# Mixture of experts, two layers per tile: hidden activations computed already transposed, and both weight parts in one product

## The chip, the cores and the metric

One Trainium2 chip, of which the kernel uses one core. The time is device time in microseconds (us) of one execution, as a median over runs. The engines are TensorE (PE: matmuls; its weight loads are shown as PEld and its sequencer's own instructions as PEldq), VectorE (DVE), ScalarE (ACT), GpSimd (POOL) and SyncE (SP); they run their own instructions in order and wait for each other through semaphores.

## What is computed

A linear cross-attention layer and, on its output, a mixture of experts: each of the 2048 tokens goes through two of eight experts. Only the second half matters here:

```python
gate_logits = einsum('bsd,ed->bse', x, gate_w)
top_v, top_i = top_k(gate_logits, 2)
gates = softmax(top_v)
combine = sum(one_hot(top_i, 8) * gates[..., None], axis=-2)
out = zeros_like(x)
for e in range(8):
    h = relu(einsum('bsd,fd->bsf', x, w1[e]))     # 256 -> 1024
    y = einsum('bsf,df->bsd', h, w2[e])           # 1024 -> 256
    out = out + combine[..., e, None] * y
return x_in + out
```

x here is the layer-normed token row; x_in is the row before that norm.

## The kernel before

The core runs a first pass over the context, two passes over the tokens (attention, then output projection, norm and gate), a stretch that sorts the 4096 pairs of token and expert into tiles, and then the expert loop, `pass4`. In parallel with the first stages the weights of the experts are loaded, scaled and split into two f16 parts, high and low, so that an fp32 product becomes three f16 products (high by high, high by low, low by high; `products`). The parts of an expert's w1 or w2 lie in `w_sb`, 2048 high values per partition and then 2048 low ones (`split`).

The expert loop has 39 tiles (`ST`) of 128 slots, each tile of one expert, whose number is read into a register from `exp_i` (`expert`, a `value_load`). Every operand address in `w_sb` depends on that register. Steps 2 to 35 are a hardware loop of two steps a turn, the others are written out. `par` is the parity of a tile and picks one of two buffers.

What happens to a tile j, by engine:

- POOL, `gather`: copies the column of row numbers (L917), then gathers 128 rows of normed tokens (both f16 parts, 512 values) from `x2_rows` in HBM by an indirect DMA (L919).
- PE, `rows_T`: four f16 transposes of 128x128 into PSUM (L458). DVE, `rows_out`: copies them to `gT_sb` (L1265).
- PE, `layer1`: h of 128 slots by 1024, in two PSUM banks of 512 columns; 12 products with 512 columns each, slots as the stationary operand, w1 streaming (L613 to L615).
- ACT: relu of each half into `hidden_sb`, in fp32 (L818).
- PE, `step4`: transposes the eight 128x128 blocks of `hidden_sb` in fp32 (L458). ACT casts them to the high part of `hT_sb` (L824), DVE takes the difference as the low part (L1272).
- PE, layer 2 in `step4`: 24 products of 256 columns, blocks of `hT_sb` stationary, w2 streaming (L613 to L615).
- ACT, `gated`: scales y by the slot's gate into `y_sb` (L832). POOL: copies row numbers (L929) and adds y to the rows of `out` in HBM by an indirect accumulating DMA (L931).

The order of work is written by hand, per engine. PE's step j is: transposes of h of tile j, layer 1 of tile j+1, `rows_T` of tile j+2, layer 2 of tile j. POOL's step j is: gather of tile j+3, then the scatter-add of tile j, which waits until the scatter of tile j-1 has landed and y of tile j is there. ACT's step j is: relu of tile j, the casts of tile j, then `gated` of tile j-1. DVE's is: the low parts of tile j, then `rows_out` of tile j+2.

Of the kernel before, what the change touches and what calls it, by code (L numbers as in the profile page):

```python
# [29 lines left out]
F32 = mybir.dt.float32  # L30
# [65 lines left out]
def build(nc, xq, xr, ctxT, maskT, wq, wkv, wd, gamma, beta, gbT, bd, gw, w1, w2, consts, out):  # L96
    x2_rows = nc.dram_tensor("x2_rows", [N + P, 2 * D], F16).ap()

    with ExitStack() as stack:
# [133 lines left out]
        def lent(a, n, dt=F16):  # L233
# [3 lines left out]
        hT_sb, xg_sb, gT_sb, y_sb = lent(0, 2), lent(8, 1), lent(10, 1), lent(12, 1, F32)  # L237
        hidden_sb = x_sb[:, 4:8, :].rearrange("p a b -> p (a b)")
# [10 lines left out]
        h_ps, hT_ps, gT_ps, y_ps = bank[0:2], bank[2:4], bank[4][:, :].bitcast(F16), bank[5:7]  # L249
# [54 lines left out]
        relu_done, hTps_done = sem("relu_done"), sem("hTps_done")  # L304
        hhi_done, hlo_done, yps_done, y_done, added, grow_first = (
            sem(n) for n in ("hhi_done", "hlo_done", "yps_done", "y_done", "added", "grow_first"))
# [31 lines left out]
        def split(k):  # L338

            both = w_sb[:, col(k)].rearrange("p a n -> p (a n)").bitcast(F16)  # L340
            return both[:, 0:UNIT], both[:, UNIT:2 * UNIT]

# [112 lines left out]
        def _(pe):  # L455
# [148 lines left out]
            def expert(j, layer):  # L604

                e = pe.value_load(exp_i[0:1, col(j)], min_val=0, max_val=E - 1)
                return split(layer * E + e)

            def products(dst, parts, first, last):


                (s_hi, s_lo), (m_hi, m_lo) = parts
                nc.tensor.matmul(dst, s_hi, m_hi, start=first, stop=False)  # L613
                nc.tensor.matmul(dst, s_hi, m_lo, start=False, stop=False)  # L614
                return nc.tensor.matmul(dst, s_lo, m_hi, start=False, stop=last)  # L615

            def layer1(j, par):

                w = expert(j, 0)
                wait(pe, gT_done, j + 1)  # L620
                for half in range(2):
                    wait(pe, relu_done, (j - 1) * 2 + half + 1)
                    for c in range(DC):
                        last = products(h_ps[half][:, :],
                                        ([gT_sb[:, par, (i * DC + c) * P:(i * DC + c + 1) * P] for i in range(2)],
                                         [part[:, c * F + half * 512:c * F + (half + 1) * 512] for part in w]),
                                        c == 0, c == DC - 1)
# [687 lines left out]
```

## Time and profile before

| | us |
|---|---|
| median of 3 runs | 537.62 (537.39 to 537.95) |
| the profiled execution | 536.28 |
| its span, first to last instruction | 534.0 |
| PE busy in the span | 419.9 (79%) |
| DVE, ACT, POOL busy | 268.3, 256.3, 229.4 |

The rows further down come from the profiled execution, with times from the start of its span. In them a matmul's busy time is modelled with its way through the array, so that consecutive ones overlap; the distance between starts is the pace. The page's second part cuts the span into 40 slices; in those from about 280 us to 520 us PE stands at 9 tenths or more, and its granted clock (PEclk, a share of the full 2.4 GHz) at 9 or more. In the stages ahead of that, PE is busy for 5 to 7 tenths of most slices and the granted clock changes between its two levels.

### The profile page before, as it was taken

Reading aid. Unit: us, or ns where it says so; the run is one execution under the profiler, and the core shown is the slowest. Engines: PE = TensorE matmul, PEld = TensorE weight load, DVE = VectorE, ACT = ScalarE, POOL = GpSimd, SP = SyncE. Lnnn points to the kernel's source line nnn. Section 1 sums busy time; section 2 is a strip of 40 time slices with the busy share of each in tenths; the row PEclk is TensorE's granted clock in tenths of the full one; section 3 lists DMA queues with packets and bytes.
Section 4 is the critical chain, followed back from the end, with each engine's and each line's share of the span. In section 5 each row is a group of like instructions: output and inputs, shape, how many; then the busy total and the mean of one; then the engine's idle time right before and its main releaser. Section 6 shows DMA issues by size and latency. Waiting matters only on the chain. (4 is left out here: it accounts for less than half of the span.)

```text
span 534.0 us, 10383 instructions
## 1 busy us (share of the span) xinstructions
PE 419.9 (79%) x2568; PEld 284.7 (53%) x2569; DVE 268.3 (50%) x779; ACT 256.3 (48%) x499; POOL 229.4 (43%) x281
## 2 busy tenths in 40 slices
PE   6686456777669777761179999999999999999990
PEld 2343234554435544341137777777777777777770
DVE  2798769889817589879812222232222222232220
ACT  1576635566766667565024334444443334444430
POOL 0444628666314344313423454444554444444531
PEclk9899758888979798555579999999999999999996
DMA  7788920011471111600011222222222222222211
GB/s 195 242 264 274 346 89 1 1 39 39 136 260 50 60 59 59 223 25 0 4 37 21 43 46 40 48 41 39 39 39 40 44 44 41 48 39 39 39 22 20
DMA packets 22580, 41.84 MB, mean 78 GB/s; under 512 B 3393, under 2 KB 17090, under 8 KB 21410
## 3 DMA queue, kind: packets, MB, share of 16 engines
q1 hardware_dynamic: 12770, 23.01, 13.0%
q0 software_dynamic: 7488, 10.23, 12.0%
q10 hardware_dynamic: 2304, 8.39, 5.0%
q8 instruction: 8, 0.13, 0.1%
q14 instruction: 10, 0.08, 0.0%
HBM read 29.95 MB, written 9.57 MB: 74 GB/s over the span
## 5 line engine op out<-in xcount | busy, mean ns | idle before, releaser
L613 PE MATMUL bank<-w_sb,x_sb 128*128 x468 | 145.0, 310 | 1.8 <-ACT x_sb L832 1.2
L614 PE MATMUL bank<-w_sb,x_sb 128*128 x468 | 145.0, 310 | 0.0
L615 PE MATMUL bank<-w_sb,x_sb 128*128 x468 | 145.0, 310 | 0.0
L1272 DVE TENSOR_TENSOR x_sb<-bank,x_sb 128x512 f16<-128x512 f32 x78 | 50.4, 687 | 130.8 <-ACT x_sb L824 130.8
L931 POOL DMA_INDIRECT out<-x_sb,row_sb x39 | 62.4, 1599 | 91.9 <-ACT x_sb L832 91.2
L824 ACT CAST x_sb<-bank 128x512 f16<-128x512 f32 x78 | 42.0, 588 | 100.7 <-PE bank L458 100.7
L818 ACT ACTIVATE x_sb<-bank 128x512 f32<-128x512 f32 x78 | 46.6, 597 | 60.3 <-PE bank L615 60.3
L615 PEld LDWEIGHTS bank<-w_sb,x_sb 128*128 128x128 f16 x468 | 45.9, 98 | 22.3 <-issue 0.7
L613 PEld LDWEIGHTS bank<-w_sb,x_sb 128*128 128x128 f16 x468 | 45.9, 98 | 20.1 <-issue 3.4
L614 PEld LDWEIGHTS bank<-w_sb,x_sb 128*128 128x128 f16 x468 | 45.8, 98 | 18.1 <-issue 0.8
L919 POOL DMA_INDIRECT x_sb<-x_rows,grow_sb x39 | 39.5, 1014 | 31.0 <-POOL grow_sb L917 31.0
L1265 DVE COPY x_sb<-bank 128x512 f16<-128x512 f16 x39 | 16.6, 425 | 54.5 <-PE bank L458 54.5
L470 PE MATMUL bank<-ident 128*128 128x512 f16 x126 | 42.8, 460 | 0.0
L458 PE MATMUL bank<-c_sb,x_sb 128*128 128x128 f32 x312 | 40.7, 273 | 0.3 <-ACT x_sb L818 0.3
L481 PE MATMUL bank<-wkv_sb,x_sb 128*128 128x512 f32 x64 | 33.3, 655 | 4.7 <-DMA x_sb<-in_ctxT 4.7
L458 PEld LDWEIGHTS bank<-c_sb,x_sb 128*128 128x128 f32 x312 | 35.3, 140 | 1.1 <-ACT x_sb L818 0.5
L518 PE MATMUL bank<-wq_sb,work 128*128 128x256 f32 x64 | 22.2, 479 | 13.8 <-ACT work L659 12.8
L458 PE MATMUL bank<-c_sb,work 128*128 128x128 f32 x96 | 22.4, 321 | 13.5 <-POOL work L890 5.0
L917 POOL COPY grow_sb<-work 128x1 uint32 (+1 forms) x39 | 27.5, 704 | 6.1 <-DVE work L1248 5.4
L979 DVE SCALAR_TENSOR_TENSOR w_sb<-w_sb,w_scale 128x1024 f16<-128x1024 f32 (+1 forms) x20 | 28.2, 1411 | 3.3 <-issue 3.0
L895 POOL TENSOR_TENSOR work<-work,gamma_sb 128x256 f32<-128x256 f32 x16 | 12.9, 803 | 37.2 <-ACT work L659 37.2
L846 POOL TENSOR_TENSOR work<-work,gamma_sb 128x256 f32<-128x256 f32 x16 | 11.6, 727 | 38.5 <-ACT work L659 38.5
(164 smaller groups left out, 703.1 us busy)
## 6 DMA issues: line engine op xcount, KB each, us to landing
w_sb<-in_w ACTq DMA_DIRECT2D x16, 512.0 KB, 4.7
w_sb<-in_w SPq DMA_DIRECT2D x8, 1024.0 KB, 6.9
x_sb<-in_ctxT SPq DMA_DIRECT2D x16, 128.0 KB, 3.5
w_sb<-in_xq SPq DMA_DIRECT2D x4, 512.0 KB, 6.0
x_sb<-in_xr SPq DMA_DIRECT2D x1, 2048.0 KB, 8.4
w_sb<-w_sb SPq DMA_DIRECT2D x16, 128.0 KB, 2.4
out<-wkv_sb SPq DMA_DIRECT2D x16, 128.0 KB, 1.7
x_rows<-vgb_sb SPq DMA_DIRECT2D x16, 128.0 KB, 1.8
```

The lines of the kernel that those rows point to most:

```text
L458: last = nc.tensor.transpose(dst[:, c * P:(c + 1) * P], src[:, c * P:(c + 1) * P], eye)
L470: nc.tensor.matmul(ps[:, :], ident16[:, :], ident16[:, :].unsqueeze(1).to_broadcast([P, 4, P]), start=True, stop=True)
L481: last = nc.tensor.matmul(kv_ps[u][:, :], ctx_sb[:, u, c, :], wkv_sb[:, c, :], start=(c == 0), stop=(c == DC - 1))
L613: nc.tensor.matmul(dst, s_hi, m_hi, start=first, stop=False)
L614: nc.tensor.matmul(dst, s_hi, m_lo, start=False, stop=False)
L615: return nc.tensor.matmul(dst, s_lo, m_hi, start=False, stop=last)
L818: nc.scalar.activation(hidden_sb[:, half * 512:(half + 1) * 512], h_ps[half][:, :], ACT.Relu).then_inc(relu_done, 1)
L824: nc.scalar.copy(hT_sb[:, 0, half * 512:(half + 1) * 512], hT_ps[half][:, :]).then_inc(hhi_done, 1)
L919: nc.gpsimd.indirect_dma_start(out=xg_sb[:, par], out_offset=None, in_=x2_rows, in_offset=bass.IndirectOffsetOnAxis(ap=grow_sb[:, par], ax ...
L931: nc.gpsimd.indirect_dma_start(out=out, out_offset=bass.IndirectOffsetOnAxis(ap=row_sb[:, par], axis=0), in_=y_sb[:, par], in_offset=None, ...
L979: nc.vector.scalar_tensor_tensor(lo[:, a:b], unit(k)[:, a:b], w_scale[:, col(k)], hi[:, a:b], ALU.mult, ALU.subtract).then_inc(wlo_done, 1)
L1272: nc.vector.tensor_tensor(hT_sb[:, 1, a:b], hT_ps[half][:, :], hT_sb[:, 0, a:b], ALU.subtract).then_inc(hlo_done, 1)
```

## The change

Layer 1 is turned round: blocks of 128 columns of w1 are now the stationary operand and the gathered rows stream, so that h comes out transposed, 128 hidden units by 128 slots, in 48 products of 128 columns. `hidden_sb` and the eight fp32 transposes of a step go. ACT's relu writes the high part of `hT_sb` at once; DVE takes max(h, 0) minus the high part as the low part. There are two `hT_sb` and two pairs of PSUM banks for h, by parity.

The parts of w2 now lie in turns of 256 columns, high and low (`split2`). Layer 2 multiplies the high part of a block of h with both at once, 512 columns, into a whole PSUM bank, and the low part of h with the high part of w2, 256 columns, into the first half. y is the sum of the bank's halves: ACT scales the first half, and DVE adds the scaled second half.

PE's step j is now: `rows_T` of tile j+2, the expert numbers of tiles j and j+1, and then, for each of the eight blocks f, layer 2 of tile j and layer 1 of tile j+1.

```diff
+            def layer1(j, par, w, f):
+                dst = hT_ps[par][f // 4][:, f % 4 * P:(f % 4 + 1) * P]
+                if f % 4 == 0 and live(j - 2, ST):
+                    wait(pe, hlo_done, (j - 2) * 2 + f // 4 + 1)
+                for c in range(DC):
+                    at = c * F + f * P
+                    w_hi, w_lo = (part[:, at:at + P] for part in w)
+                    g_hi, g_lo = (gT_sb[:, par, (i * DC + c) * P:(i * DC + c + 1) * P] for i in range(2))
+                    nc.tensor.matmul(dst, w_hi, g_hi, start=(c == 0), stop=False)
+                    nc.tensor.matmul(dst, w_hi, g_lo, start=False, stop=False)
+                    last = nc.tensor.matmul(dst, w_lo, g_hi, start=False, stop=(c == DC - 1))
+                if f % 4 == 3:
                     last.then_inc(hps_done, 1)
+            def layer2(j, par, w, f):
+                if f % 4 == 0:
+                    wait(pe, hlo_done, j * 2 + f // 4 + 1)
+                h_hi, h_lo = (hT_sb[par][:, part, f * P:(f + 1) * P] for part in range(2))
+                nc.tensor.matmul(y_ps[par][:, :], h_hi, w[:, f * 2 * D:(f + 1) * 2 * D], start=(f == 0), stop=False)
+                last = nc.tensor.matmul(y_ps[par][:, 0:D], h_lo, w[:, f * 2 * D:f * 2 * D + D], start=False, stop=(f == FC - 1))
+                if f == FC - 1:
+                    last.then_inc(yps_done, 1)
             def step4(j, par):
-                for half in range(2):
-                    wait(pe, relu_done, j * 2 + half + 1)
-                    if live(j - 1, ST):
-                        wait(pe, hlo_done, (j - 1) * 2 + half + 1)
-                    transpose(hT_ps[half], hidden_sb[:, half * 512:(half + 1) * 512], 4, hTps_done)
-                if live(j + 1, ST):
-                    layer1(j + 1, 1 - par)
                 if live(j + 2, ST):
                     rows_T(j + 2, par)
-                w = expert(j, 1)
+                w2_of = pairs_of(E + expert(j))
+                if live(j + 1, ST):
+                    w1_of = split(expert(j + 1))
+                    wait(pe, gT_done, j + 2)
                 wait(pe, y_done, j - 1)
-                for c in range(FC):
-                    if c % 4 == 0:
-                        wait(pe, hlo_done, j * 2 + c // 4 + 1)
-                    last = products(y_ps[par][:, 0:D],
-                                    ([hT_sb[:, part, c * P:(c + 1) * P] for part in range(2)],
-                                     [part[:, c * D:(c + 1) * D] for part in w]), c == 0, c == FC - 1)
-                last.then_inc(yps_done, 1)
+                for f in range(FC):
+                    layer2(j, par, w2_of, f)
+                    if live(j + 1, ST):
+                        layer1(j + 1, 1 - par, w1_of, f)
...
             def step4(j, par):            # ACT
+                if live(j - 1, ST):
+                    wait(act, yps_done, j - 1)
                 for half in range(2):
                     wait(act, hps_done, j * 2 + half + 1)
-                    if live(j - 1, ST):
-                        wait(act, hTps_done, (j - 1) * 2 + half + 1)
-                    nc.scalar.activation(hidden_sb[:, half * 512:(half + 1) * 512], h_ps[half][:, :], ACT.Relu).then_inc(relu_done, 1)
-                for half in range(2):
-                    wait(act, hTps_done, j * 2 + half + 1)
-                    if live(j - 1, ST):
-                        wait(act, yps_done, j)
-                    nc.scalar.copy(hT_sb[:, 0, half * 512:(half + 1) * 512], hT_ps[half][:, :]).then_inc(hhi_done, 1)
+                    nc.scalar.activation(hT_sb[par][:, 0, half * 512:(half + 1) * 512], hT_ps[par][half][:, :],
+                                         ACT.Relu).then_inc(hhi_done, 1)
                 if live(j - 1, ST):
                     gated(j - 1, 1 - par)
-                nc.scalar.mul(y_sb[:, par], y_ps[par][:, 0:D], slot_gate[:, col(j)]).then_inc(y_done, 1)
+                nc.scalar.mul(y_sb[:, par], y_ps[par][:, 0:D], slot_gate[:, col(j)]).then_inc(ylead_done, 1)
...
                     wait(dve, hhi_done, j * 2 + half + 1)
-                    nc.vector.tensor_tensor(hT_sb[:, 1, a:b], hT_ps[half][:, :], hT_sb[:, 0, a:b], ALU.subtract).then_inc(hlo_done, 1)
+                    nc.vector.scalar_tensor_tensor(hT_sb[par][:, 1, a:b], hT_ps[par][half][:, :], 0.0, hT_sb[par][:, 0, a:b],
+                                                   ALU.max, ALU.subtract).then_inc(hlo_done, 1)
+                if live(j - 1, ST):
+                    gated(j - 1, 1 - par)
                 if live(j + 2, ST):
                     rows_out(j + 2, par)
+            def gated(j, par):            # DVE
+                wait(dve, ylead_done, j + 1)
+                nc.vector.scalar_tensor_tensor(y_sb[:, par], y_ps[par][:, D:], slot_gate[:, col(j)], y_sb[:, par],
+                                               ALU.mult, ALU.add).then_inc(y_done, 1)
```

On PE, in the hardware loop of the kernel before, the row transposes and the start of layer 2 behind them stand so (`ident` is the f16 identity, `work` holds the expert numbers, an ISA row is a register instruction, here one that forms an address or a count):

```order
L314 ISA
L458 MATMUL bank<-ident,x_sb 128x128 [waits gT_done,gathered0]
L458 MATMUL bank<-ident,x_sb 128x128 x3
L606 ISA
L606 TENSOR_LOAD work
L606 ISA x2
L613 ISA [waits hlo_done,y_done]
L613 MATMUL bank<-w_sb,x_sb 128x256
L614 ISA
L614 MATMUL bank<-w_sb,x_sb 128x256
L615 MATMUL bank<-w_sb,x_sb 128x256
```

Layer 1 of the next tile stands ahead of these rows, and one expert number is read at each layer. In the changed kernel a step of the same loop begins so:

```order
L470 MATMUL bank<-ident,x_sb 128x128 [waits gT_done,gathered0]
L470 MATMUL bank<-ident,x_sb 128x128 x3
L618 ISA
L618 TENSOR_LOAD work
L618 ISA x3
L618 TENSOR_LOAD work
L618 ISA x2
L313 REGISTER_ALU [waits gT_done]
L313 ISA [waits y_done]
L640 ISA [waits hlo_done]
L640 MATMUL bank<-w_sb,x_sb 128x512
L641 MATMUL bank<-w_sb,x_sb 128x256
```

The row transposes and both reads of an expert number now stand ahead of every product of the step. Behind them, one of the step's eight blocks on PE, layer 2 (L640, L641) and then layer 1 (L629 to L631):

```order
L640 ISA
L640 MATMUL bank<-w_sb,x_sb 128x512
L641 MATMUL bank<-w_sb,x_sb 128x256
L629 ISA
L629 MATMUL bank<-x_sb,w_sb 128x128
L630 MATMUL bank<-x_sb,w_sb 128x128
L631 ISA
L631 MATMUL bank<-x_sb,w_sb 128x128
L629 ISA
L629 MATMUL bank<-x_sb,w_sb 128x128
L630 MATMUL bank<-x_sb,w_sb 128x128
L631 ISA
```

The last product of the block, L631, follows. Before, three products shared two ISA rows; here eight share five. On POOL nothing moved; a step of the changed kernel, the gather (L931, L933) ahead of the scatter-add (L943, L945):

```order
L931 ISA [waits gTps_done]
L931 COPY grow_sb<-work 128x1
L933 DMA x_sb<-x_rows,grow_sb 128x512 [waits grow_done,consts_in]
L313 REGISTER_ALU
L943 ISA [waits added]
L943 COPY row_sb<-work 128x1
L945 DMA out<-x_sb,row_sb 2176x256 [waits y_done,row_done,consts_in]
```

These are L917 to L931 of the kernel before, in the same order.

## Rows read from the trace of the kernel before

**Rows 1.** The page: span, and busy time of PE with its matmuls.

```profile
span 534.0 us, 10383 instructions
PE 419.9 (79%) x2568; PEld 284.7 (53%) x2569; DVE 268.3 (50%) x779; ACT 256.3 (48%) x499; POOL 229.4 (43%) x281
```

**Rows 2.** Windows, two steps: length, busy us per engine, PEclk, DMA share, GB/s.

```profile
400.00:412.60 12.60, 12.60 (x98) 9.21 (x97) 3.42 (x6) 5.27 (x11) 5.97 (x9) 1.00 0.26 42
```

**Rows 3.** Timeline, PE: start, length, engine, line, operation, tiles, count.

```profile
402.42 1.04 PE L458 MATMUL bank<-c_sb,x_sb 128*128 128x128 f32 x8
...
403.29 0.38 PE L613 MATMUL bank<-w_sb,x_sb 128*128 x1
...
405.88 0.39 PE L458 MATMUL bank<-ident,x_sb 128*128 128x128 f16 x4
...
406.10 0.27 PE L613 MATMUL bank<-w_sb,x_sb 128*128 x1
...
412.19 0.39 PE L458 MATMUL bank<-ident,x_sb 128*128 128x128 f16 x4
```

**Rows 4.** Timeline, DVE and ACT in the same step; in brackets idle time before.

```profile
403.67 1.29 DVE L1272 TENSOR_TENSOR x_sb<-bank,x_sb 128x512 f16<-128x512 f32 x2 [3.25 <-ACT x_sb L824]
...
404.01 0.49 ACT L832 ACTIVATE x_sb<-bank,work 128x256 f32<-128x256 f32 x1
...
406.08 0.60 ACT L818 ACTIVATE x_sb<-bank 128x512 f32<-128x512 f32 x1 [0.70 <-PE bank L615]
```

**Rows 5.** Timeline, POOL: the scatter-add and the gather behind it.

```profile
405.34 1.60 POOL L931 DMA_INDIRECT out<-x_sb,row_sb  x1 [2.17 <-ACT x_sb L832]
...
407.93 1.01 POOL L919 DMA_INDIRECT x_sb<-x_rows,grow_sb  x1 [0.80 <-POOL grow_sb L917]
```

**Rows 6.** DMA issues from 300 to 500 us: count, median us to landing.

```profile
x_sb<-x_rows,grow_sb POOLq DMA_INDIRECT x32, 2.8
out<-x_sb,row_sb POOLq DMA_INDIRECT x32, 3.8
```

**Rows 7.** PE's register instructions: count, duration ns, first and last start; 405.38:407.4, then 270.75:271.75.

```profile
L613 PEldq FUSED_REGOPS  x8: 46/46/74, 405.4 to 407.2; - x8
L614 PEldq FUSED_REGOPS  x8: 46/46/46, 405.5 to 407.3; - x8
L613 PEldq FUSED_REGOPS  x4: 46/46/65, 270.8 to 271.6; - x4
```

**Rows 8.** Timeline, PE in layer 1 of the first tile.

```profile
271.74 0.64 PE L615 MATMUL bank<-w_sb,x_sb 128*128 x1
272.17 0.63 PE L613 MATMUL bank<-w_sb,x_sb 128*128 x1
```

**Rows 9.** PE's sequencer reading an expert number, 407.9:408.8, and waits to 408.9.

```profile
L606 PEldq FUSED_REGOPS  x2: 46/98/151, 407.9 to 408.4; - x2
L606 PEldq TENSOR_LOAD <-work x1: 298/298/298, 408.0 to 408.0; - x1
L606 PEldq SEQ_ASSERT  x1: 18/18/18, 408.6 to 408.6; - x1
L314 PEldq EVENT_SEMAPHORE  x3: 51/51/51, 407.6 to 408.8; - x3
```

**Rows 10.** Windows in the second pass: columns as in rows 2.

```profile
104.10:107.50 3.40, 1.65 (x9) 1.18 (x9) 3.14 (x8) 1.35 (x4) 3.40 (x3) 1.00 0.00 0
107.50:110.90 3.40, 3.17 (x11) 1.86 (x11) 2.97 (x10) 2.91 (x6) 2.02 (x2) 0.50 0.66 152
110.90:114.30 3.40, 2.93 (x18) 2.23 (x17) 3.02 (x8) 2.92 (x6) 1.41 (x1) 1.00 0.01 2
```

**Rows 11.** Timeline around the loop's start, and POOL at its end.

```profile
254.26 4.05 POOL L907 TENSOR_TENSOR w_sb<-w_sb 128x2048 f16<-128x2048 f32 x1 [2.06 <-ACT w_sb L809]
...
275.39 0.60 PE L458 MATMUL bank<-c_sb,x_sb 128*128 128x128 f32 x4
...
518.58 1.57 POOL L931 DMA_INDIRECT out<-x_sb,row_sb  x1 [2.00 <-ACT x_sb L832]
...
523.60 1.56 POOL L931 DMA_INDIRECT out<-x_sb,row_sb  x1 [0.75 <-issue]
```

More of the change, by code:

```diff
@@ L303, in build @@
             sem(n) for n in ("grow_done", "row_done", "gTps_done", "gT_done", "hps_done"))
-        relu_done, hTps_done = sem("relu_done"), sem("hTps_done")
-        hhi_done, hlo_done, yps_done, y_done, added, grow_first = (
-            sem(n) for n in ("hhi_done", "hlo_done", "yps_done", "y_done", "added", "grow_first"))
+        hhi_done, hlo_done, yps_done, ylead_done, y_done, added, grow_first = (
+            sem(n) for n in ("hhi_done", "hlo_done", "yps_done", "ylead_done", "y_done", "added", "grow_first"))
         LAG2, LAG3 = 6, 8
@@ L341, in split, with pairs_of, split2, raw2 @@
             return both[:, 0:UNIT], both[:, UNIT:2 * UNIT]
+        def pairs_of(k):
+            return w_sb[:, col(k)].rearrange("p a n -> p (a n)").bitcast(F16)
+        def split2(k, a, b):
+            both = pairs_of(k).rearrange("p (c i d) -> p c i d", i=2, d=D)
+            return both[:, a // D:b // D, 0], both[:, a // D:b // D, 1]
+        def raw2(k, a, b):
+            return unit(k)[:, a:b].rearrange("p (c d) -> p c d", d=D)
         HALF = UNIT // 2
@@ L602, in rows_T @@
                 transpose(gT_ps, xg_sb[:, par], 2 * DC, gTps_done, ident16[:, :])
[L604 to L615, printed above, removed]
@@ L617, in layer1 @@
-            def layer1(j, par):
-                w = expert(j, 0)
-                wait(pe, gT_done, j + 1)
-                for half in range(2):
[L622 to L627, printed above, removed]
-                    last.then_inc(hps_done, 1)
@@ L630, in step4, with expert @@
-            def step4(j, par):
-                for half in range(2):
-                    wait(pe, relu_done, j * 2 + half + 1)
-                    if live(j - 1, ST):
-                        wait(pe, hlo_done, (j - 1) * 2 + half + 1)
-                    transpose(hT_ps[half], hidden_sb[:, half * 512:(half + 1) * 512], 4, hTps_done)
-                if live(j + 1, ST):
-                    layer1(j + 1, 1 - par)
+            def expert(j):
+                return pe.value_load(exp_i[0:1, col(j)], min_val=0, max_val=E - 1)
@@ L649, in step4 @@
-                last.then_inc(yps_done, 1)
+                for f in range(FC):
+                    layer2(j, par, w2_of, f)
+                    if live(j + 1, ST):
+                        layer1(j + 1, 1 - par, w1_of, f)
             rows_T(0, 0)
             rows_T(1, 1)
-            layer1(0, 0)
+            w1_of = split(expert(0))
+            wait(pe, gT_done, 1)
+            for f in range(FC):
+                layer1(0, 0, w1_of, f)
             pe.wait_ge(wlo_done, SPLIT + 2)
@@ L684, in leading, with leading2 @@
                                          scale=w_scale[:, col(k)]).then_inc(whi_done, 1)
+            def leading2(k, half, count):
+                a, b = half * HALF, (half + 1) * HALF
+                plain(act, (wlo_done, count - half))
+                nc.scalar.activation(split2(k, a, b)[0], raw2(k, a, b), ACT.Copy,
+                                     scale=w_scale[:, col(k)]).then_inc(whi_done, 1)
             act.wait_ge(consts_in, 16)
@@ L792, in step3 @@
                 if live(i, 2 * E - 4):
-                    leading(E + (i - half) // 2, half, 2 * E + i)
+                    leading2(E + (i - half) // 2, half, 2 * E + i)
             pass23(act, step3, LAG3)
@@ L808, in _ @@
                 act.wait_ge(wlo_done, SPLIT + i)
-                nc.scalar.copy(split(k)[0], unit(k)).then_inc(whi_done, 1)
+                nc.scalar.copy(split2(k, 0, UNIT)[0], raw2(k, 0, UNIT)).then_inc(whi_done, 1)
             act.wait_ge(slots_done, 1)
@@ L905, in _ @@
                 pool.wait_ge(whi_done, SPLIT + i + 1)
[L906 to L907 removed]
+                hi, lo = split2(k, 0, UNIT)
+                nc.gpsimd.tensor_tensor(lo, raw2(k, 0, UNIT), hi, ALU.subtract).then_inc(wlo_done, 1)
             pool.wait_ge(slot_done, 1)
@@ L979, in rest, with rest2 @@
                 nc.vector.scalar_tensor_tensor(lo[:, a:b], unit(k)[:, a:b], w_scale[:, col(k)], hi[:, a:b],
+                                               ALU.mult, ALU.subtract).then_inc(wlo_done, 1)
+            def rest2(k, a, b, count):
+                wait(dve, whi_done, count + 1)
+                hi, lo = split2(k, a, b)
+                nc.vector.scalar_tensor_tensor(lo, raw2(k, a, b), w_scale[:, col(k)], hi,
                                                ALU.mult, ALU.subtract).then_inc(wlo_done, 1)
@@ L1169, in step3 @@
                 if live(i, 2 * E - 4):
-                    rest(E + (i - half) // 2, half * HALF, (half + 1) * HALF, 2 * E + i)
+                    rest2(E + (i - half) // 2, half * HALF, (half + 1) * HALF, 2 * E + i)
             pass23(dve, step3, LAG3)
```

10 lines of the change are left out of this document (4 added, 6 removed).

## The prediction

> **What bounds the kernel now.** I read first the page's busy shares, then the stage windows, then the order of time inside one step of the expert loop, then what each engine there waits for, and last what PE's sequencer does. The page says PE 79% over the whole span [rows 1]; that is an average over stages. In the stretch of the expert loop the window view says 12.60 us of 12.60 busy at a granted clock of 1.00, the 2.4 GHz level [rows 2], so there the stream of matmuls is the bound. One step of this loop lasts 6.31 us (row transposes at 405.88 and again at 412.19), 39 steps in all, from about 275.4 us [rows 3, 11]. It is made of: eight fp32 transposes, 402.42 to 403.29, 0.87 us; layer 1 of the next tile, 403.29 to 405.88, 2.59 us (12 products of 512 columns, 0.216 each); four f16 row transposes, 405.88 to 406.10, 0.22 us; layer 2 of this tile, the other 2.63 us (24 products of 256 columns, 0.11 each) [rows 3]. ACT, DVE and POOL wait in this loop.
>
> Two things hide under that full stream and the busy shares don't show them. First the **chain through GpSimd**: y of a tile is scaled (ACT L832, 404.01 to 404.50), its scatter-add starts at 405.34, and only behind it, since POOL runs in order, come the index copy and the gather (407.93) [rows 4, 5]; the gather lands 2.8 us later, at 410.73 [rows 6], and its row transposes run at 412.19. So the gather is 1.46 us early, and from y being done to the landing it is 0.84 + 2.59 + 2.8 = 6.23 us. Second **PE's sequencer**: a matmul whose expert is read from a register has an address instruction ahead of it, shown as FUSED_REGOPS on PE's queue. They last 46 ns, but follow each other only every 127 ns: 16 of them in turns (eight each at L613 and L614) between 405.4 and 407.3, 15 gaps in 1.9 us, with one or two pairs of weight load and matmul between. That isn't the matmuls' pace: in the first tile the four of L613, with one of L614 behind each, start between 270.8 and 271.6, 0.8 us for six gaps or 0.13 each [rows 7], when the matmuls follow at 0.43 us (271.74, 272.17), at the lower clock level [rows 8]. Reading an expert's number is dearer: address 407.9, load 408.0, check 408.6, some 0.75 us until the next instruction goes [rows 9]. A step has 24 address instructions and two such reads, 24 x 0.127 + 1.5 = 4.5 us and some waits: under 6.31, so hidden.
>
> **The change, part by part.** Matmul columns: both layers keep theirs, 6144 each. Layer 1 turned round is 48 products of 128 columns; the nearest row are the f16 transposes, 0.055 us each with a weight load each [rows 3], so 48 x 0.055 = 2.64 us. Layer 2 is 8 x (0.216 + 0.11) = 2.61 us. With the row transposes' 0.22 the stream of a step is 5.47 us; the 0.87 us of fp32 transposes go. If the stream stayed the bound, a step would lose 0.84 us.
>
> The sequencer gets more. One block is now five address instructions (one for the 512-column product, two for each of the two halves of the contraction in layer 1), so 40 in a step: 40 x 0.128 = 5.1 us. Both expert reads now stand at the head of the step, with no product behind them that could be issued: 1.5 us. Around them stand the wait and the issue of the row transposes, 0.2 us, and six counters and waits of about 0.1 each (estimated from 408.6 to 408.8 for two in a row [rows 9]), 0.6 us; two pairs in the middle of the step add 0.4 us, the last products 0.1. Together E - S = 7.9 us from the moment S at which the gathered rows are there to the end E of the step's last product. Five address instructions take 0.64 us and the matmuls of a block 0.66 us, so the queue holds hardly any store, and the 2.2 us at the head are idle on the array. With 0.25 us for the loop's branch (estimated, not among the rows) the sequencer alone makes about 8.1 us a step. Bounds: at 0.12 an instruction 7.8, at 0.15 (estimates from the rounding of those rows and a fifth on top) 9.0.
>
> The chain through GpSimd gets longer at its start and is needed earlier. The row transposes stood behind layer 1, in the middle of the step; now they stand at its start, and y of a tile is ready only at its end. After E the second half of the next tile's relu runs on ACT ahead of the scaling: 0.2 us until ACT starts (405.88 to 406.08), 0.6 for the relu [rows 4]; DVE then forms that half's low part, 0.69 (two take 1.29 [rows 4]), and behind it on DVE, in order, adds y's second half, a new instruction of 256 columns. No row shows it: ACT's 0.49 for 256 columns and DVE's 0.65 for 512 bound it, I take 0.45. y is done at E + 1.95. Before it was 2.08 after layer 2 (402.42 to 404.50), so this part stays as it is. Then 0.84 + 2.59 + 2.8 [rows 5, 6] and 0.07 until PE sees it: S two steps later is E + 8.25. So two steps take 7.9 + 8.25 = 16.15 us, 8.08 a step: the two bounds meet. Here the gather's margin of 1.46 us is gone and PE waits at the head of steps, with all its products queued behind that wait. Bounds 15.7 and 17.
>
> The clock: in earlier stages it fell to 0.50 (the 1.2 GHz level) for the 3.4 us behind a stretch in which PE was busy for 1.65 of 3.40 us, and rose behind one of 3.17 [rows 10]. Step heads of 2.2 us and more without products are like the first. A fallen stretch loses up to 1.7 us of products, of which a part runs on under the next head. I take 0.5 us in two steps, bounds 0 and 0.9 (some such stretch in every two steps, half of it covered).
>
> Nothing else reaches the end: ACT loses two casts of 0.53 and keeps under 2 us a step. The w2 parts are written in turns of 256 columns; if GpSimd's last piece (4.05 us, ends 258.3 [rows 11]) became twice as slow, it would still end ahead of the first tile's products, about 271; for the earlier pieces I keep 0 to 2 us. Layer 1 of the first tile has the same columns at the same clock, so step 0 starts at about 275.5.
>
> The sum: 275.5 + 18 x 16.15 = 566.2 for the start of step 36; + 7.9 for it; + 7.7 for step 37 (no row transposes): 581.8. Then y and its scatter's start, 1.95 + 0.84; its landing, 3.8 [rows 6]; 1.2 until the last scatter starts (518.58 + 3.8 to 523.60 [rows 11]), 589.6; and from that to the end of the span 10.4 as now (523.60 to 534.0 [rows 1, 11]): 600.0. With 18 x 0.5 for the clock 609. The profiled execution took 536.28 for a span of 534.0, 2.3 around it: 611.3; the median of the runs is 1.3 higher than the profiled one: **612.6 us**, 75 slower.
>
> A rule that speaks on the 128-column products: the Trainium skill, "TensorE: Matmul & The Clock Gate", section "Back-to-back issue gap", has about 81 ns for each N=128 matmul in a sustained stream of weight-load and matmul pairs, and warns that the isolated gap under-counts. The row here shows 55 ns, but for four in a row only, so the trace doesn't exclude it.
>
> **Rivals.** (a) Address instructions run ahead under the products after all, so that only the GpSimd chain is left: E - S = 5.5, two steps 5.5 + 8.25 = 13.75, 6.9 a step: 43 us less than above in 18 pairs, and no fall of the clock: about 558 to 566. Against it: the even 127 ns gaps at both clock levels. (b) Weight loads make each 128-column product dearer, at worst the 0.11 of the 256-column ones (that a load and a product each have to pass the array for every 128 columns speaks for it, the four transposes against); midway between the rows, at 0.08, the blocks take 8 x 0.81, E - S = 9.1, two steps 17.3: 18 x 1.2 = 21 more, about 632. The Trainium skill's 81 ns (same page and section) would give the same. (c) Not slower: the product stream stays the bound and the change saves 37 x 0.84 = 31 us, 506 us. For it: the stream is the bound now, at 100%. It decides only if PE's sequencer keeps so far ahead that E - S is 5.5 and the chain from E to the landed rows is under 12.6 - 5.5 = 7.1 us instead of 8.25; half the 0.84 ahead of the scatter and the 0.69 of the low part would have to go. I see nothing that takes them away.
>
> **Chances.** Forecast (sequencer and chain together) 0.72, 596 to 626; (a) 0.12; (b) 0.10; (c) 0.04; 0.02 for others. The range reaches from a partly hidden sequencer to (b): 580 to 636. About 0.2% is what a measurement of this kernel can tell from no change: faster 0.04, within 0.01, slower 0.95.
>
> **What would show it.** In the changed profile: steps of about 8.1 to 8.5 us; five FUSED_REGOPS in each block about 0.13 apart; PE idle some 2 us at each step's head, put down to issue or to the gathered rows; the gather landing just ahead of the row transposes, with no margin; a granted clock under 1.00 in the loop; the fp32 transposes gone. The prediction is wrong if PE is still full in the loop (then c), if steps of 6.9 us end on the gather with no idle inside the blocks (a), or if 128-column products follow at 0.08 with the sequencer ahead (b).

## The result, and the profile after

The changed kernel takes **613.99 us** (median of 4 runs, 613.40 to 616.83) against 537.79 for the kernel before on the same chip (4 runs): ratio 1.143, 95% interval 1.140 to 1.146. It is slower by 76 us; the forecast was 612.6. The profiled execution took 616.83 us with a span of 614.6, at a mean granted clock of 0.838.

The page of the kernel after, its first lines (span, busy time and share) and two rows of its groups of instructions; they answer to [rows 1].

```profile
span 614.6 us, 12317 instructions
...
PE 432.8 (70%) x3348; PEld 303.0 (49%) x3349; DVE 285.4 (46%) x818; ACT 214.3 (35%) x421; POOL 229.4 (37%) x281
...
L640 PE MATMUL bank<-w_sb,x_sb 128*128 x312 | 129.8, 417 | 36.8 <-issue 28.4
...
L470 PE MATMUL bank<-ident,x_sb 128*128 128x128 f16 x156 | 15.7, 225 | 41.4 <-DMA x_sb<-x_rows,grow_sb 41.4
```

The matrix engine, full in the expert loop before, now has idle time ahead of two lines: 41.4 us ahead of the row transposes, for the gather, and 36.8 us ahead of layer 2's first product, most of it "issue". The timeline of PE over two steps of the loop, only the row transposes and some layer 2 products (as [rows 3]):

```profile
421.20 0.39 PE L470 MATMUL bank<-ident,x_sb 128*128 128x128 f16 x4
422.01 0.39 PE L640 MATMUL bank<-w_sb,x_sb 128*128 x1 [0.42 <-issue]
422.67 0.38 PE L640 MATMUL bank<-w_sb,x_sb 128*128 x1
...
429.35 0.40 PE L470 MATMUL bank<-ident,x_sb 128*128 128x128 f16 x4 [1.90 <-DMA x_sb<-x_rows,grow_sb]
431.18 0.39 PE L640 MATMUL bank<-w_sb,x_sb 128*128 x1 [1.43 <-DVE x_sb L1286]
...
432.94 0.63 PE L640 MATMUL bank<-w_sb,x_sb 128*128 x1
434.22 0.63 PE L640 MATMUL bank<-w_sb,x_sb 128*128 x1
...
438.24 0.39 PE L470 MATMUL bank<-ident,x_sb 128*128 128x128 f16 x4
```

Two steps take 438.24 - 421.20 = 17.04 us (12.62 before, 2 x 6.31). They are not alike. In the first, blocks follow at 0.66 us, but the step waits 1.90 us at its end for the next gathered rows. The second has another 1.43 us of idle time between its row transposes and its first product: its reads and addresses can start only when the rows are there (first address instruction of layer 2 at 431.05, product at 431.18). The profile puts this piece down to DVE, but the sequencer is at work all through it. In the second step, blocks stand 1.28 us apart for a while. The windows over the same time (columns as in [rows 2]) say why: the granted clock.

```profile
415.20:418.60 3.40, 3.40 (x25) 2.68 (x24) 0.00 (x0) 0.00 (x0) 1.19 (x2) 0.50 0.38 72
418.60:432.20 13.60, 9.85 (x115) 7.44 (x114) 4.30 (x8) 3.12 (x6) 4.79 (x6) 1.00 0.12 19
432.20:435.60 3.40, 3.40 (x25) 2.68 (x24) 0.00 (x0) 0.00 (x0) 1.19 (x2) 0.51 0.48 77
```

Once in every two steps the clock stands at 0.50, the 1.2 GHz level, for 3.4 us. These stretches begin 17 us apart and lie in the step behind the gather wait, after 1.90 and 1.43 us of idle time with only the four row transposes between them.

The chain through GpSimd, on ACT, DVE and POOL (as [rows 4, 5]), from the last product before 421.20 to the landing:

```profile
421.40 0.60 ACT L837 ACTIVATE x_sb<-bank 128x512 f16<-128x512 f32 x1 [2.06 <-PE bank L631]
421.89 0.47 ACT L846 ACTIVATE x_sb<-bank,work 128x256 f32<-128x256 f32 x1
```

```profile
422.02 0.69 DVE L1293 SCALAR_TENSOR_TENSOR x_sb<-bank,x_sb 128x512 f16<-128x512 f32 x1 [1.97 <-ACT x_sb L837]
422.63 0.47 DVE L1303 SCALAR_TENSOR_TENSOR x_sb<-bank,work,x_sb 128x256 f32<-128x256 f32 x1
```

```profile
423.95 1.60 POOL L945 DMA_INDIRECT out<-x_sb,row_sb  x1 [6.93 <-DVE x_sb L1303]
424.99 0.77 POOL L931 COPY grow_sb<-work 128x1 uint32 x1
426.54 1.01 POOL L933 DMA_INDIRECT x_sb<-x_rows,grow_sb  x1 [0.79 <-POOL grow_sb L931]
```

With the median of 2.8 us to landing, as before [rows 6], the rows are there at 429.34, and the row transposes start at 429.35. PE's sequencer in the step between (as [rows 7, 9]): the two reads of an expert number, then the step's eight addresses of layer 2.

```profile
L618 PEldq TENSOR_LOAD <-work x2: 301/308/314, 420.2 to 421.0; - x2
L618 PEldq SEQ_ASSERT  x2: 18/18/18, 420.8 to 421.6; - x2
```

```profile
L640 PEldq FUSED_REGOPS  x8: 46/46/74, 421.9 to 426.4; - x8
```

Seven gaps between the eight take 4.5 us, 0.64 each, with five address instructions in each: 0.13 us apiece, as predicted.

### The profile page after: what moved, and what is told of

Same layout as the page of the kernel before. It is cut to its first block and busy times, and to the rows that moved or that the text cites. A ratio compares the mean times of both kernels' runs of the same rounds, so it can differ in the third digit from the quotient of the medians.

```text
span 614.6 us, 12317 instructions
## 1 busy us (share of the span) xinstructions
PE 432.8 (70%) x3348; PEld 303.0 (49%) x3349; DVE 285.4 (46%) x818; ACT 214.3 (35%) x421; POOL 229.4 (37%) x281
## 5 line engine op out<-in xcount | busy, mean ns | idle before, releaser
L1293 DVE SCALAR_TENSOR_TENSOR x_sb<-bank,x_sb 128x512 f16<-128x512 f32 x78 | 53.9, 691 | 233.2 <-ACT x_sb L837 233.2
L640 PE MATMUL bank<-w_sb,x_sb 128*128 x312 | 129.8, 417 | 36.8 <-issue 28.4
L837 ACT ACTIVATE x_sb<-bank 128x512 f16<-128x512 f32 x78 | 46.6, 597 | 282.9 <-PE bank L631 282.9
L629 PE MATMUL bank<-x_sb,w_sb 128*128 128x128 f16 x624 | 134.4, 236 | 0.4 <-issue 0.4
L630 PE MATMUL bank<-x_sb,w_sb 128*128 128x128 f16 x624 | 134.2, 236 | 0.0
L631 PE MATMUL bank<-x_sb,w_sb 128*128 128x128 f16 x624 | 134.2, 236 | 0.0
L945 POOL DMA_INDIRECT out<-x_sb,row_sb x39 | 62.4, 1599 | 172.4 <-DVE x_sb L1303 171.6
L641 PE MATMUL bank<-w_sb,x_sb 128*128 x312 | 92.0, 295 | 0.0
L629 PEld LDWEIGHTS bank<-x_sb,w_sb 128*128 x624 | 66.7, 107 | 44.2 <-issue 13.4
L630 PEld LDWEIGHTS bank<-x_sb,w_sb 128*128 x624 | 66.9, 107 | 5.7
L631 PEld LDWEIGHTS bank<-x_sb,w_sb 128*128 x624 | 66.8, 107 | 0.1
L640 PEld LDWEIGHTS bank<-w_sb,x_sb 128*128 128x128 f16 x312 | 32.8, 105 | 45.1 <-issue 43.3
L933 POOL DMA_INDIRECT x_sb<-x_rows,grow_sb x39 | 39.5, 1013 | 31.4 <-POOL grow_sb L931 31.4
L470 PE MATMUL bank<-ident,x_sb 128*128 128x128 f16 x156 | 15.7, 225 | 41.4 <-DMA x_sb<-x_rows,grow_sb 41.4
L641 PEld LDWEIGHTS bank<-w_sb,x_sb 128*128 128x128 f16 x312 | 33.0, 106 | 0.1
L470 PEld LDWEIGHTS bank<-ident,x_sb 128*128 128x128 f16 x156 | 9.8, 99 | 45.0 <-DMA x_sb<-x_rows,grow_sb 39.7
L931 POOL COPY grow_sb<-work 128x1 uint32 (+1 forms) x39 | 27.5, 705 | 6.1 <-DVE work L1269 5.4
L909 POOL TENSOR_TENSOR work<-work,gamma_sb 128x256 f32<-128x256 f32 x16 | 12.9, 804 | 37.6 <-ACT work L670 37.6
```

The costliest lines, as they stand in the source:

```text
L470: last = nc.tensor.transpose(dst[:, c * P:(c + 1) * P], src[:, c * P:(c + 1) * P], eye)
L629: nc.tensor.matmul(dst, w_hi, g_hi, start=(c == 0), stop=False)
L630: nc.tensor.matmul(dst, w_hi, g_lo, start=False, stop=False)
L631: last = nc.tensor.matmul(dst, w_lo, g_hi, start=False, stop=(c == DC - 1))
L640: nc.tensor.matmul(y_ps[par][:, :], h_hi, w[:, f * 2 * D:(f + 1) * 2 * D], start=(f == 0), stop=False)
L641: last = nc.tensor.matmul(y_ps[par][:, 0:D], h_lo, w[:, f * 2 * D:f * 2 * D + D], start=False, stop=(f == FC - 1))
```

## Experiments

**1. The row transposes in the middle of the step** (the gather gets its margin back):

```diff
-                if live(j + 2, ST):
-                    rows_T(j + 2, par)
...
                 for f in range(FC):
                     layer2(j, par, w2_of, f)
                     if live(j + 1, ST):
                         layer1(j + 1, 1 - par, w1_of, f)
+                    if f == 3 and live(j + 2, ST):
+                        rows_T(j + 2, par)
```

> Changed kernel, but the four row transposes of tile j+2 stand behind the fourth of the eight blocks, in the middle of the step, instead of at its head; nothing else is moved. Theory (two bounds met, PE's sequencer and the chain through GpSimd): the gather then has over 4 us more and no step waits for it; what is left is PE's sequencer, 1.9 us of head, 5.2 us of blocks and half of 0.5 us of loop, about 7.4 us a step: span near 575 us, and a granted clock nearer 1.00. Rival 1 (the sequencer is hidden, the chain alone counts): the step falls to the product stream of 5.5 us, span near 505 us. Rival 2 (the chain's wait costs nothing, the sequencer is all): span stays near 614 us.

Measured 583.58 us, span 581.4, ratio 1.089 (1.081 to 1.097). The waits of this kernel, 300 to 500 us (us in total, times, longest):

```profile
PEld bank L640 <- issue: 46.6, 27, 2.2
PE bank L640 <- DVE x_sb L1303: 25.0, 13, 2.0
```

No wait for the gather is left. The idle time stands at the step's head, where the sequencer reads and forms addresses. The second row is put down to DVE's addition to y of the tile just before; but the step waits for y two tiles back (`wait(pe, y_done, j - 1)`), done a step earlier, and the sequencer is at work without a pause through such a head (413.0 to 415.2), so this is the head's time too. Scatter-adds start 15.02 us apart for two steps where the clock stays at 1.00: the sequencer alone costs some 7.5 us a step, over the 6.3 of before. The clock falls to 0.50 for 3.4 us here too, four times between 300 and 500 us. A pair with such a stretch and the pair behind it take 30.5 us together instead of 30.0: a fall costs 0.5 us, because the head behind it is shorter by the rest (0.46 us idle instead of 1.5).

**2. No addresses from registers.** Expert 0 for every tile; the choice of the expert is left out, so reads and address instructions go, and all else stays:

```diff
             def expert(j):
-                return pe.value_load(exp_i[0:1, col(j)], min_val=0, max_val=E - 1)
+                return 0
```

> Changed kernel, but PE takes the weights of expert 0 for every tile, so no expert number is read and no matmul has an address instruction ahead of it; the choice of the expert in the products is left out. Theory: only the chain through GpSimd is left: 5.5 us of products and 8.15 us from a step's end to the landed rows in every two steps, 13.65 us, span near 551 us if the clock stays up; with 2.65 us of wait in every two steps it may fall behind each, then up to 1.7 us more in two steps, near 582 us. Rival (the chain is no bound, the sequencer is all): 5.5 us a step, near 502 us.

Measured 556.23 us, ratio 1.038 (1.024 to 1.051). Its waits, same stretch:

```profile
PEld bank L470 <- DMA x_sb<-x_rows,grow_sb: 33.7, 14, 2.7
PE bank L470 <- DMA x_sb<-x_rows,grow_sb: 33.4, 20, 2.5
```

Now only the gather is waited for. Two steps take 13.7 us at a clock of 1.00, rival (a)'s 13.75, and 15.2 to 15.4 in the three pairs in which the clock falls. So each of the two bounds is there without the other, and each alone is slower than before; and where the gather's chain is the bound, a fallen stretch costs 1.5 to 1.7 us and not 0.5.

**3. Both** edits, 1 and 2 (again without the choice of the expert):

> Both edits of the two runs before in one: weights of expert 0 for every tile (the choice of the expert left out), row transposes in the middle of the step. Theory: neither bound is left, so the step is the stream of products, 5.5 us, at a granted clock of 1.00: span near 502 us. If 128-column products follow each other more slowly than 0.055 us, as a rival has it at 0.08 us, the step is 6.7 us and the span near 545 us.

Measured 505.01 us, ratio 0.942 (0.935 to 0.949). The window from 300 to 400 us:

```profile
300.00:400.00 100.00, 100.00 (x1229) 80.60 (x1227) 38.95 (x73) 28.45 (x55) 54.25 (x73) 1.00 0.29 47
```

PE is full again, at 11.07 us for two steps: the product stream by itself is as short as worked out (5.47 us a step), and rival (c)'s time is real for a kernel without the two other bounds. It also excludes 0.08 us for a 128-column product over a whole run: 48 of them would add 1.2 us a step.

**4. Seven 512-column products, of which nothing is used, behind the row transposes,** so that PE is busy while the sequencer reads:

```diff
                 if live(j + 2, ST):
                     rows_T(j + 2, par)
+                    keep_busy(bank[7], 7)
```

> Changed kernel, and behind the row transposes at the head of a step seven products of 512 columns into an unused PSUM bank (1.5 us at the full clock), which PE can run while its sequencer reads the expert numbers; their result is unused. Theory (the fallen clock costs about 1.8 us in two steps, 17.07 instead of 15.3 us): the clock stays up and the span falls to about 585 us. If the clock costs only the 0.5 us in two steps that the prediction took: about 605 us. If the clock costs nothing, or the fillers delay the products behind them: 614 us or more.

Measured 591.11 us, ratio 1.103 (1.095 to 1.111): more work, and 26 us less span. Its window and its row transposes:

```profile
300.00:400.00 100.00, 94.04 (x964) 65.58 (x962) 27.42 (x52) 19.79 (x39) 38.64 (x51) 1.00 0.20 33
```

```profile
401.84 0.40 PE L470 MATMUL bank<-ident,x_sb 128*128 128x128 f16 x4 [0.97 <-DMA x_sb<-x_rows,grow_sb]
...
409.25 0.39 PE L470 MATMUL bank<-ident,x_sb 128*128 128x128 f16 x4
...
417.39 0.40 PE L470 MATMUL bank<-ident,x_sb 128*128 128x128 f16 x4 [0.92 <-DMA x_sb<-x_rows,grow_sb]
```

The clock stays at 1.00. Two steps are 7.41 + 8.14 = 15.55 us. So the fallen clock of the changed kernel is worth 17.04 - 15.55 = 1.5 us in two steps, and this run shows the other terms without it: 7.41 from gathered rows to the end of the products, 8.14 from there to the next gathered rows. The fillers hardly lengthen the 7.41: layer 2's first product comes 1.89 us behind the start of the row transposes (401.84 to 403.73), 1.83 in the changed kernel (429.35 to 431.18). Experiment 2 gives the same price for a fall.

**5. Layer 2's new form alone,** in the kernel before, layer 1 and the order as they were:

```diff
-                    last = products(y_ps[par][:, 0:D], ...)
+                    h_hi, h_lo = (hT_sb[:, part, c * P:(c + 1) * P] for part in range(2))
+                    nc.tensor.matmul(y_ps[par][:, :], h_hi, w[:, c * 2 * D:(c + 1) * 2 * D], ...)
+                    last = nc.tensor.matmul(y_ps[par][:, 0:D], h_lo, w[:, c * 2 * D:c * 2 * D + D], ...)
```

> One part alone: the kernel before with only layer 2 changed (w2 parts in turns of 256 columns, one product of 512 columns and one of 256 for each block, y summed from two halves by ACT and DVE); layer 1, the fp32 transposes and the order of the step as before. Theory: the product stream has the same columns (6.3 us a step), the sequencer eight address instructions less, y is ready 0.4 us later, inside the gather's margin of 1.46 us: no change, span 533 to 536 us. Rival (the strided weight parts or the later y cost): slower by 5 us or more.

Measured 540.54 us, ratio 1.007 (1.004 to 1.009): a little slower, not the same. Two steps take 12.77 us instead of 12.61. Idle time ahead of PE's weight loads, 300 to 500 us:

```profile
PEld bank L660 <- issue: 2.6, 13, 0.3
```

That is 0.2 us at layer 2's first product in nearly every second step (16 pairs in that stretch), 0.16 for the pair, 2.9 us over 18. The loop's turn comes once in two steps, so it fits; why the sequencer gets there later than before was not separated.

**6. Layer 1 turned round alone,** layer 2 and the order of the kernel before kept: first all of layer 1, then the row transposes, then layer 2. It has 48 address instructions a step, 32 and 16.

```diff
-                for half in range(2):
-                    ...
-                    transpose(hT_ps[half], hidden_sb[:, half * 512:(half + 1) * 512], 4, hTps_done)
                 if live(j + 1, ST):
-                    layer1(j + 1, 1 - par)
+                    w = expert(j + 1, 0)
+                    wait(pe, gT_done, j + 2)
+                    for f in range(FC):
+                        layer1(j + 1, 1 - par, w, f)
```

> The other part alone: the kernel before with only layer 1 turned round, all eight blocks of it and then the row transposes and the 24 products of layer 2 as before, no alternation; the fp32 transposes go. Address instructions per step: 32 + 16 = 48. Theory (sequencer): 48 x 0.125 + 1.5 + 0.7 = 8.2 us a step, no wait for the gather (the row transposes are in the middle), span near 604 us. Rival (the alternation and the head of the step are what costs, not the address instructions): the stream of 5.5 us, span near 505 us.

Measured 613.04 us, ratio 1.143 (1.139 to 1.147). The window, and the idle time in it:

```profile
300.00:400.00 100.00, 87.15 (x897) 68.89 (x895) 19.89 (x36) 19.53 (x35) 35.54 (x48) 1.00 0.19 32
```

```profile
PE bank L612 <- issue: 14.2, 24, 0.7
PE bank L625 <- issue: 11.5, 23, 0.8
```

No gather is waited for and the clock is at 1.00; still it is as slow as the whole change, at 16.93 us for two steps (a span of 610.1 where 604 was expected). So PE's sequencer, address instructions and reads together, can cost all of it. In layer 1 a pair of address instructions takes 0.25 us, while its three products take 0.17.

**7. One read fewer.** Experiment 1, and the number read for the next tile in the loop's first step is used again in its second: three reads in two steps instead of four.

```diff
+            def next_expert(j, par):
+                value = expert(j + 1)
+                kept[:] = [(not isinstance(j, int), 1 - par), value]
+                return value
...
-                w2_of = pairs_of(E + expert(j))
+                w2_of = pairs_of(E + this_expert(j, par))
```

> The changed kernel with the row transposes in the middle of the step (first experiment), and besides in the loop's second step the expert number that the first one has read is used again, so that three are read in two steps instead of four. Nothing about the matmuls changes. Theory (PE's sequencer is the bound once the chain is gone): 0.75 us less in two steps, some 13 us, span near 568 us. Rival (the sequencer hides behind the matmuls or behind another wait): no change, 581 us.

Measured 566.89 us, ratio 1.057 (1.052 to 1.061); two steps take 14.31 instead of 15.02 us where the clock stays at 1.00 (it falls here too). A read is worth 0.71 us, close to the 0.75 of [rows 9], and nearly all of it is on the path.

**8. Half of it.** Only the second half of h is turned round; the first half keeps 512-column products and four fp32 transposes. That leaves 28 address instructions; reads as in 7, row transposes after the third block.

```diff
+                for f in range(FC):
+                    layer2(j, par, w2_of, f)
+                    if more and f < DC:
+                        half_a(j + 1, 1 - par, w1_of, f)
+                    if f == 2 and live(j + 2, ST):
+                        rows_T(j + 2, par)
+                    if more and f >= 3 and f < 7:
+                        half_b(j + 1, 1 - par, w1_of, f + 1)
+                    if more and f == 4:
+                        turn_a(j + 1)
```

> Only the second half of h is turned round (16 address instructions in layer 1); the first half is made as before (6 products of 512 columns, relu in fp32, four fp32 transposes, cast), layer 2 as in the changed kernel, row transposes in the middle of the step, and the expert number that a step has read for the next tile is used again in the loop's second step. Address instructions per step: 8 + 4 + 16 = 28. Theory (the sequencer has to stay under the stream): sequencer 28 x 0.125 + 1.1 + 0.75 = 5.4 us, stream 2.61 + 1.29 + 1.33 + 0.22 + 0.44 = 5.9 us; the stream is the bound, 0.4 us a step less than before the change: span near 519 us, faster than both kernels. Rival (turning any part round is what costs, by its 128-column products): between the two kernels, near 570 us.

Measured 537.02 us, ratio 0.999 (0.996 to 1.002): no gain, against the expectation. The timeline of PE and the sequencer's reads in two steps:

```profile
403.48 0.38 PE L672 MATMUL bank<-w_sb,x_sb 128*128 x1
404.58 0.39 PE L672 MATMUL bank<-w_sb,x_sb 128*128 x1 [0.61 <-issue]
...
410.16 0.38 PE L672 MATMUL bank<-w_sb,x_sb 128*128 x1
410.52 0.39 PE L672 MATMUL bank<-w_sb,x_sb 128*128 x1
```

```profile
L622 PEldq TENSOR_LOAD <-work x3: 298/301/312, 402.7 to 409.0; - x3
```

Blocks of layer 2 at a step's boundary stand 0.36 us apart at 410.16, and 1.10 at 403.48: every second head, the one with the loop's branch and two reads, costs 0.74 us. The pair takes 5.94 + 6.69 = 12.63, no less than before. The stream's own saving is there, and the head eats it.

**9. That loop longer.** The same kernel with PE's loop over four tiles, the number read afresh only at the loop's head:

```diff
-            pass4(pe, step4)
+            for j in range(4):
+                step4(j, j % 2)
+            with pe.Fori(1, ST // 4) as i:
+                for u in range(4):
+                    fresh[0] = u == 0
+                    step4(i * 4 + u, u % 2)
+            for j in range(ST // 4 * 4, ST):
+                step4(j, j % 2)
```

> The half-turned kernel (second half of h turned round, first half as before, row transposes after the third block), with TensorE's loop over four tiles instead of two, and the expert number read once more only at the loop's head: five reads in four tiles instead of six, and one loop branch instead of two. In the half-turned kernel two tiles took 12.61 us, and TensorE's sequencer was at work in nearly all of it: heads of 2.24 (with the loop's branch, 0.5) and 1.50 us, two bodies of 4.44; the matmul stream itself needed 2 x 5.94 = 11.88, and stood idle 0.75 us at the head with the branch. Theory, the sequencer's head is what ate the half-turned kernel's gain: four tiles cost the sequencer 2 x 12.61 - 0.5 - 0.75 = 23.97, so 11.98 for two, 0.63 less, over some 18 pairs 11 us: span 534.0 - 11 = 523, time about 526, ratio to before 0.98. Rival, something else holds the pair of tiles at 12.6 (GpSimd's gather and scatter, the chain by way of the first half's transposes): no change, 534 to 539 us.

Measured 532.39 us, ratio 0.993 (0.990 to 0.995): less than the 0.98 expected. The steps are 5.93, 5.95, 5.94 and 7.05 us long. At the loop's head PE is idle:

```profile
401.23 0.39 PE L672 MATMUL bank<-w_sb,x_sb 128*128 x1 [1.02 <-issue]
```

Summing the sequencer's work over the loop was the mistake. In three steps it is ahead of the stream, but that lead isn't kept for the fourth, and the loop's turn costs 1.1 us each time. The trace shows where the lead goes: layer 2 of a tile needs the low part of its first half of h, and DVE makes that just ahead of the step. The head at 407, DVE's low part and the next address instruction of layer 2:

```profile
406.32 0.69 DVE L1341 TENSOR_TENSOR x_sb<-bank,x_sb 128x512 f16<-128x512 f32 x1 [1.96 <-ACT x_sb L886]
```

```profile
L672 PEldq FUSED_REGOPS  x1: 74/74/74, 407.0 to 407.0; - x1
```

The sequencer is through with its read at 406.53 and stands until the low part is done at 407.01. So it enters every step without a lead. At the loop's head, branch and two reads take longer than this wait.

**10 and 11. A loop over eight tiles (against experiment 9), and no loop at all, the 39 steps written out in place of all of it:**

```diff
-            with pe.Fori(1, ST // 4) as i:
-                for u in range(4):
+            with pe.Fori(0, (ST - 4) // 8) as i:
+                for u in range(8):
                     fresh[0] = u == 0
-                    step4(i * 4 + u, u % 2)
+                    step4(i * 8 + 4 + u, u % 2)
```

```diff
+            for j in range(ST):
+                step4(j, j % 2)
```

> The half-turned kernel with TensorE's loop over eight tiles (four loops of eight instead of eight of four). In the run with a loop of four, three tiles took 5.94 us each, which is the stream, and the fourth 7.05: the loop's branch and two reads cost 1.1 us once per loop, and what the sequencer gains on the other three is not kept. Theory, that price is paid once per loop: four of eight such gaps go, 4 x 1.1 = 4.4 us: span 529.5 - 4.4 = 525, ratio to before 0.985. Rival, the sequencer's work counts as a sum over the loop: in a loop of four it already lies under the stream's, so nothing more is to be had, 529 to 530 us.

> The half-turned kernel with TensorE's 39 tiles written out, without a loop, and one read of an expert number in each. Theory, all eight gaps of 1.1 us go: span 529.5 - 8.8 = 521, ratio to before 0.977. Rival, the longer program of TensorE costs something of its own (more code to fetch while the tiles run): a step above 5.94 us at full clock, 525 us or more.

Measured 526.81 us with eight (ratio 0.981, 0.978 to 0.983) and 527.86 without a loop (0.985, 0.982 to 0.987). Eight tiles give about what a price of 1.1 us for each turn of the loop foretells (4.4 us expected, 2.8 less span, 5.6 less time; a step with a turn takes 7.0 us, the others 5.94); **it is the fastest version of this study that computes everything, 9.8 us under the kernel before**; the version without a loop is so near that the two intervals overlap. Without a loop PE has no idle left by the window:

```profile
300.00:400.00 100.00, 99.92 (x891) 66.78 (x889) 36.91 (x67) 36.24 (x67) 49.14 (x66) 1.00 0.28 46
```

but each step is 6.05 us instead of 5.94: at the boundary of two steps, layer 2's blocks are 0.46 us apart (404.22 to 404.68) and not 0.36. The rival put such a step down to the longer program, but the first written-out tiles of experiment 10 have the same 0.46 (284.51 to 284.97), with a short program. In a written-out tile the semaphore wait for DVE's low part is an instruction of its own ahead of the address instruction, and the product starts 0.27 us behind the end of that low part (404.41 to 404.68); in experiment 10's loop it is 0.17 (406.86 to 407.03). That is the 0.1 us.

## Why the prediction was right, and where it was not

- **Stream and 128-column products: right.** 5.47 us a step was worked out, experiment 3 shows 5.53. The 0.055 us of four transposes hold for whole steps of 48 products with a weight load each. The Trainium skill, "TensorE: Matmul & The Clock Gate", section "Back-to-back issue gap", has about 81 ns for such a stream; the measurement is 55 ns, and it decides. Rival (b) is out.
- **Sequencer: the mechanism right, the term too large.** Address instructions keep 0.13 us apart and stay on the path (experiments 1, 2, 6, 7). But E - S, put at 7.9 us, is 7.41 in experiment 4. The head was summed to 2.3 us and takes the sequencer 1.7 behind a gather wait in the changed kernel (429.35 to 431.05); the two waits in the middle were given 0.4, but the 40 addresses from 421.88 on are through at 427.11, 5.2 us, which leaves them 0.1. The "sequencer alone", 8.1 us a step, is 7.5 in experiment 1.
- **Chain through GpSimd: right.** 8.25 us were worked out; 8.15 (421.20 to 429.35) in the changed kernel, 8.14 in experiment 4. y was done at E + 1.90 (1.95 predicted), and the new addition on DVE took 0.47 (0.45).
- **The clock: the step that failed.** I took 0.5 us in two steps, with bounds 0 and 0.9. It costs 1.5 (experiment 4; experiment 2 agrees), outside those bounds. Half of the fallen stretch was to run on under the next head; in fact it lies in the step behind the gather wait, which ends late by nearly all of it: 8.89 us instead of 7.41. The chain to the next gather starts at that late end, so nothing of it is won back. In experiment 1, where no step waits for the gather, the head does cover the rest and a fall costs the 0.5 us taken.
- **The sum: right within 1.4 us, and that is luck.** Its errors have opposite signs. Two steps came to 17.04 us instead of 16.15 + 0.5 = 16.65: 1.0 more for the clock, 0.5 less for E - S, 0.1 less for the chain. Step 36 starts at 583.01 us, 7.8 behind the 566.2 + 9 = 575.2 of the sum; from there to the end of the span it is 31.6 us instead of 33.8, so the span is 614.6 instead of 609. The last step to 612.6 added 1.3 for the median over the profiled run, as before; this time the profiled run lay 2.8 above its median. So the median met the forecast within 1.4 us, though the span missed it by 5.6.
- **"PE idle some 2 us at each step's head": half right.** In every second step it is more: 1.90 us for gathered rows and, behind the row transposes, 1.43 while the sequencer reads. The other head shows 0.42, since the sequencer begins its reads there at 420.2, while products go on until 421.2. The gather's margin is gone in every second step only: the rows used at 438.24 were issued at 432.65 and, with the median of 2.8 us, had landed 2.8 us before.
- **Weights in turns of 256 columns: right.** The first row transposes of the loop start at 275.76 us, where 275.5 was forecast for step 0.
- **Rivals (a) and (c)** are what is left when the addresses go (556 us) and when the gather's margin comes back too (505 us); neither was open to the change as written.

## What to carry to other kernels

Count what the matrix engine's sequencer must issue for operands addressed through registers, reads and loop turns included, beside the columns: trading wide products for many narrow ones pays only up to the point where its work for a step is below the stream's, and a lead gained in one step doesn't pay for a later head when a wait for another engine stands at each head. Look at what ends the longest chain back to the next transfer before its consumer moves to the head of a step. And a gap at the head can cost twice, once itself and once through the clock of the products behind it, which idle-time rows don't show; what the fall costs depends on what ends the step: 1.5 us here where a chain starts at the late end, 0.5 where the next head covered the rest.

## What was not expected of the hardware

- Seven useless 512-column products per step shortened the span by 26 us (614.6 to 588.9), because the clock then stood at 1.00 instead of falling to 0.50 for 3.4 us in 17.
- In experiment 6 PE was busy 87% of the window by the profile, in pieces with gaps of 0.3 to 0.8 us, and the granted clock stayed at 1.00; the changed kernel, with gaps of 0.4, 1.9 and 1.4 us in two steps, the last two with only four row transposes between them, lost it.
- One turn of PE's hardware loop with two reads cost 0.74 us of the stream in a loop of two tiles, and 1.0 to 1.1 us in loops of four and eight, however many steps without a turn lay between. Why 0.74 in one and more in the others was not separated.
